# Transposed tiles of wout stored in pairs through ScalarE's queue instead of singly through GpSimd's

## What was changed

The stores of `p6_tout` are issued by ScalarE, after every second copy, 256 KB at a time; GpSimd has no part in the stage any more. There are three staging buffers of a pair each. ScalarE waits, before the first copy of a pair, for the store of the pair three before, and before it issues a store for its own copies. The semaphores are S0, S1 and LD instead of G0, G1 and GP.

```diff
-        SQ = ["G0", "G1", "GP"]
+        SQ = ["S0", "S1", "LD"]
...
-        for g in range(256):
-            q = SQ[g % 3]
+        for bt in range(128):
+            q = SQ[bt % 3]
             qn[q] += 1
-            store_cnt[g] = (q, qn[q])
+            store_cnt[bt] = (q, qn[q])
...
             @blk.scalar
             def _(sc):
                 for ci in range(64):
+                    rt, ch = divmod(ci, 4)
                     for u in range(4):
                         g = 4 * ci + u
+                        bt = g // 2
                         sc.wait_ge(self.sems["PE"], PEn(g))
-                        if g >= 2:
-                            q, n = store_cnt[g - 2]
+                        if u % 2 == 0 and bt >= 3:
+                            q, n = store_cnt[bt - 3]
                             sc.wait_ge(self.sems[q], c0[q] + 16 * n)
                         psb = (self.PS_C if g % 2 == 0
                                else self.PS_D).ap().bitcast(BF16)
-                        tsb = self.bap(2 * (TSB + (g % 2) * 256), [[1, 512]])
+                        tsb = self.bap(2 * (TSB + (bt % 3) * 512 + (u % 2) * 256),
+                                       [[1, 512]])
                         sc.copy(tsb, psb[:, 0:512]).then_inc(self.inc("AC", 1), 1)
-
-            @blk.gpsimd
-            def _(gp):
-                for ci in range(64):
-                    rt, ch = divmod(ci, 4)
-                    for u in range(4):
-                        g = 4 * ci + u
-                        gp.wait_ge(self.sems["AC"], ACn(g))
-                        oc0 = ch * 16 + 4 * u
-                        dst = bass.AP(self.TOUT, rt * 1048576 + oc0 * 16384,
-                                      [[128, 128], [16384, 4], [1, 128]])
-                        self.dma(gp, dst,
-                                 self.bap(2 * (TSB + (g % 2) * 256),
-                                          [[128, 4], [1, 128]]),
-                                 SQ[g % 3])
+                        if u % 2 == 1:
+                            sc.wait_ge(self.sems["AC"], self.cnt["AC"])
+                            oc0 = ch * 16 + 4 * (u - 1)
+                            dst = bass.AP(self.TOUT, rt * 1048576 + oc0 * 16384,
+                                          [[128, 128], [16384, 8], [1, 128]])
+                            self.dma(sc, dst,
+                                     self.bap(2 * (TSB + (bt % 3) * 512),
+                                              [[128, 8], [1, 128]]),
+                                     SQ[bt % 3])
```

## The computation

```python
x = x + attn(layernorm(x), ...)                   # 16 heads, causal
x = x + ffn(layernorm(x), norm_w, w_gv, w_out)
# ffn:
def _weight_quant(w):
    s = jnp.clip(jnp.mean(jnp.abs(w)), 1e-05)
    return jnp.clip(jnp.round(w / s), -1.0, 1.0) * s
def _bitlinear(x, w):
    return jnp.einsum('bsd,od->bso', _act_quant(x), _weight_quant(w))
h = _rmsnorm(x, norm_w)
value, gate = jnp.split(_bitlinear(h, w_gv), 2, axis=-1)   # w_gv (16384, 2048)
h = value * silu(gate)
return residual + _bitlinear(h, w_out)                      # w_out (2048, 8192)
```

## Where the time went without the edit

| what | value |
|---|---|
| time before, median of 2 executions | 8138.13 us (8022.35 to 8253.92) |
| the profiled execution: its time | 7818.07 us |
| the profiled execution: span of the slowest core (core 2) | 7816.5 us |
| spans of the 8 cores | 7732.9 to 7816.5 us |
| mean granted TensorE clock | 0.813 to 0.821 of full |
| busy over the span | TensorE 64%, VectorE 29%, ScalarE 19%, GpSimd 8% |
| ScalarE copies of the stage (line 1343) start from, to | 6158.2, 6782.6 us |
| granted TensorE clock from 6150 to 6780 us | 0.50 |
| GpSimd's issues of stores to TOUT, 256 of 128 KB | 219.6 us, 862 ns each |
| ScalarE's issues of stores of 256 KB in an earlier stage (Kscr) | 326 ns, 2.7 us to landing |
| SyncE's issues of loads of 128 KB from TOUT in the last stage | 360 ns, 3.0 us to landing |

### Profiler output for the unedited kernel

How to read it: one execution, slowest core, us unless ns; L and a number is a source line. 1 busy time by engine, 2 the same in 40 slices (tenths; PEclk the granted TensorE clock), 3 DMA queues, 4 the chain that set the end, 5 groups by cost and what they waited for, 6 DMA issues and landing times. The chain is left out here.

```text
span 7816.5 us, 63705 instructions; the slowest of 8 cores (7732.9 to 7816.5 us)
## 1 busy us (share of the span) xinstructions
PE 5034.9 (64%) x21575; PEld 2404.4 (31%) x21894; DVE 2299.5 (29%) x2917; ACT 1508.8 (19%) x2439; POOL 590.1 (8%) x876
## 2 busy tenths in 40 slices
PE   1666249997888666767777627777788322217676
PEld 1222124443333343334333213333333111113222
DVE  4100440001111231123331164444444233463310
ACT  4555320000000121022221022222222122210000
POOL 0111000001111000000000000000000133200000
PEclk9888569998999878878888859999977655557899
DMA  7999421111111111211111233333331345325555
GB/s 225 289 312 317 142 66 48 53 36 44 42 43 40 58 57 59 71 66 49 49 37 54 81 129 120 118 120 117 119 108 60 125 156 160 109 71 133 131 121 126
DMA packets 544586, 832.74 MB, mean 107 GB/s; under 512 B 305936, under 2 KB 389008, under 8 KB 487312
## 3 DMA queue, kind: packets, MB, share of 16 engines
q1 hardware_dynamic: 468368, 501.45, 21.2%
q0 software_dynamic: 62080, 302.05, 11.6%
q10 hardware_dynamic: 13824, 25.17, 0.9%
HBM read 702.66 MB, written 125.83 MB: 106 GB/s over the span
## 5 line engine op out<-in xcount | busy, mean ns | idle before, releaser
L1189 PE MATMUL PS_A<-AF 128*128 128x512 bf16 x1929 | 796.0, 413 | 142.9 <-DVE RMX L1176 83.0
L1195 PE MATMUL PS_B<-AF 128*128 128x512 bf16 x2048 | 842.8, 412 | 15.0 <-DVE RMX L1176 6.0
L841 PE MATMUL PS_C<-AF 128*128 128x512 f32 (+3 forms) x768 | 415.7, 632 | 344.2 <-ACT AF L912 341.7
L595 PE MATMUL PS_D<-AF 128*128 128x512 bf16 x2257 | 530.9, 394 | 147.7 <-ACT AF L615 144.6
L1547 PE MATMUL PS_SC<-AF 128*128 128x512 bf16 x2002 | 530.6, 415 | 106.6 <-DMA AF<-TOUT 69.2
L595 PE MATMUL PS_C<-AF 128*128 128x512 bf16 x2258 | 526.7, 392 | 107.1 <-ACT AF L615 71.8
L690 PE MATMUL PS_C<-AF 128*128 128x512 bf16 x1506 | 344.0, 386 | 147.7 <-DVE AF L665 146.1
L178 ACT ACTIVATE AF<-AF 128x2048 f32<-128x2048 f32 x192 | 366.4, 1909 | 280.0 <-DMA AF<-wgv 186.5
L1324 PE MATMUL PS_C<-C_idb,AF 128*128 128x128 bf16 x512 | 74.8, 300 | 486.6 <-ACT AF L1343 465.5
L595 PEld LDWEIGHTS PS_D<-AF 128*128 128x128 bf16 x2304 | 231.3, 101 | 442.1 <-issue 190.9
L808 PE MATMUL PS_SC<-AF 128*128 128x512 f32 (+1 forms) x640 | 314.1, 627 | 77.2 <-DMA AF<-Qscr 53.1
(11 more groups left out here) (158 smaller groups left out, 5822.5 us busy)
## 6 DMA issues: line engine op xcount, KB each, us to landing
AF<-wgv POOLq DMA_DIRECT2D x128, 1024.0 KB, 8.7
AF<-wgv SPq DMA_DIRECT2D x128, 1024.0 KB, 5.0
AF<-wout POOLq DMA_DIRECT2D x64, 1024.0 KB, 7.7
AF<-wout SPq DMA_DIRECT2D x64, 1024.0 KB, 5.1
AF<-TOUT SPq DMA_DIRECT2D x512, 128.0 KB, 3.0
AF<-wo SPq DMA_DIRECT2D x128, 256.0 KB, 5.9
HMID<-AF POOLq DMA_DIRECT2D x128, 256.0 KB, 2.6
TOUT<-AF POOLq DMA_DIRECT2D x256, 128.0 KB, 2.7
```

The costliest lines, as they stand in the source:

```text
L595: _pe_last = te.matmul(ps, self.bap(2 * wb[h % 2] + c * 128, [[1, 128]]), self.bap(2 * xb + c * ncols + grp * 512, [[1, 512]]), start=(c = ...
L841: te.matmul(self.PS_C.ap()[:, qlo * 128:512], self.af(VB0 + (h % 3) * 2048 + kt * 128, 128), self.af(PTB0 + (kt % 2) * 512 + qlo * 128, 51 ...
L1189: te.matmul(self.PS_A.ap(), self.bap(2 * AQ1T + c * 1024 + qt * 128, [[1, 128]]), self.bap(2 * (TT0 + mp * 8192) + c * 512, [[1, 512]]), s ...
L1195: _l = te.matmul(self.PS_B.ap(), self.bap(2 * AQ1T + c * 1024 + qt * 128, [[1, 128]]), self.bap(2 * (TT0 + mp * 8192 + 4096) + c * 512, [[ ...
```

## A guess before measuring

The DMA engines were to bound each chunk: 3.4 + 4 x 0.69 = 6.2 us, taken as 6.5, so 416 us for the stage, a gain of about 208. From 8040 us this gave 7830 us, range 7560 to 8140.

## Measured

Change in run time: -3.5%.

The changed kernel took 7716.84 us in the median of 12 executions, the kernel before 8062.08 us in the median of 10. The ratio is 0.965, with a 95% interval of 0.959 to 0.971, so the change makes the kernel 3.5% faster. In some executions of either kernel the cores of one die, or of both, ran at a lower granted clock; the ratio leaves those out and the medians don't, which is why the medians differ by 345 us and the stage of the change by only 251.

The account below looks back on a forecast made before the run.

Parts of the forecast that it names:

- this wait: In the stage turning wout into transposed tiles, ScalarE's copies wait 465.9 + 15.4 us for stores to TOUT; mostly removed.
- The new limit: In each chunk of the stage, the DMA engines bound: 3.4 + 4 x 0.69 = 6.2 us, above ScalarE's 3.3 us.
- The mis-sized term: Stores of the stage on a hardware queue: 256-byte packets at 21.6 ns, 32 per engine, 0.69 us per 128 KB.
- The allowance for incomplete overlap: In each chunk of the stage, 6.2 us of DMA time was taken as 6.5 us, 416 us for the stage.
- The forecast gain of 208 us: The stage was to go from some 624 us to 416 us, with the stages behind it keeping their work.
- The way to the other side: Stage's 256-byte writes cost four times 21.6 ns: chunk 14.5 us, stage 928 us, kernel 8440 us; slower by over 2%, chance 0.18.
- The base: Whole kernel before: 8040 us, taken from between the profiled 7818 us and the timed median of 8138 us.

## Looking back

### Why the prediction was right, and where its sizes were off

The prediction said 7830 us, in a range of 7560 to 8140, faster by over 2% as the likeliest case. The measured median is 7717 us and the ratio 0.965.

**The main cause.** Before the change two stores of 128 KB at most were under way, and ScalarE waited 481 us of the stage's 645 for them to land. With three buffers of 256 KB the stage took 394 us. The kernel before with nothing changed but six single buffers instead of two, GpSimd still issuing 128 KB at a time, took 344 us in the stage. So it is depth, the bytes under way while ScalarE goes on, that made the kernel faster. The prediction named this wait and rightly expected it to go for the most part: 191 us of it were left.

How the cycle looked before, in the timeline of core 2 (start us, us, engine, line; idle before and its releaser):

```profile
6404.56 0.59 ACT L1343 COPY AF<-PS_C 128x512 bf16<-128x512 bf16 x1 [4.76 <-DMA TOUT<-AF]
6405.04 0.59 ACT L1343 COPY AF<-PS_D 128x512 bf16<-128x512 bf16 x1
6405.68 1.50 POOL L146 DMA_DIRECT2D TOUT<-AF  x2 [4.11 <-ACT AF L1343]
6408.45 0.59 ACT L1343 COPY AF<-PS_C 128x512 bf16<-128x512 bf16 x1 [2.82 <-DMA TOUT<-AF]
```

Two copies, two issues, then nothing until a store has landed. In the changed kernel, core 4, while stores land in time:

```profile
6320.50 0.59 ACT L1346 COPY AF<-PS_C 128x512 bf16<-128x512 bf16 x1 [0.59 <-PE PS_C L1324]
6320.98 0.59 ACT L1346 COPY AF<-PS_D 128x512 bf16<-128x512 bf16 x1
6321.65 0.37 ACTq L146 DMA_DIRECT2D TOUT<-AF  x1
6322.17 0.59 ACT L1346 COPY AF<-PS_C 128x512 bf16<-128x512 bf16 x1 [0.59 <-PE PS_C L1324]
```

A pair passes every 1.67 us, which is 3.3 us in a chunk. The prediction had 3.3 us and rightly took it as no limit.

**The new limit was named rightly.** It said that each of the 64 chunks, one load of 1 MB and its stores, would be bounded by the DMA engines, with 3.4 us for the load and 2.8 us for the stores. Measured are 0.563 x 392 / 64 = 3.45 us for the load and 0.382 x 392 / 64 = 2.34 us for the stores, 5.8 us in all, or 370 us for the stage. With six buffers of 256 KB instead of three the stage took 367 to 370 us, on the core with 370 us at a share of the engines of 1.01. With three buffers, but pieces of 2 KB instead of 256 bytes, it went under that sum, to 347 us.

**The mis-sized term.** The prediction charged 0.69 us for a store of 128 KB: 32 packets for each engine at 21.6 ns. It had the 21.6 ns from all packets of SyncE's queue in 500 us of the last stage and took them for packets of 256 bytes. They are not all of that size: the same queue also loads HMID and X1scr there, in larger ones. In stretches in which that queue loads nothing but TOUT, its rows are these, first of the kernel before (core 2, 7480 to 7530 us), then of the changed one (core 4, 7343 to 7403 us), each with packets, MB and share of the 16 engines:

```profile
q1 hardware_dynamic: 22844, 5.67, 50.0%
q1 hardware_dynamic: 29511, 7.33, 53.7%
```

A packet costs 0.500 x 50 x 16 / 22844 = 17.5 ns, and 0.537 x 60 x 16 / 29511 = 17.5 ns after. The stores' packets took 0.382 x 392 x 16 / 132766 = 18.0 ns, so a store of 128 KB costs 0.58 us. That makes a chunk 0.4 us cheaper. Writes in 256-byte packets thus cost nearly what such reads cost, as the prediction assumed, and the trace of the kernel before already showed what such reads cost. The allowance for incomplete overlap, 0.3 us, was near: 394 / 64 = 6.15 us less 5.8 leaves 0.35.

Together the stage took 394 us instead of the expected 416. The forecast gain of 208 us also set two different lengths against each other: 416 us has all 64 loads in it, while the 624 us of the kernel before counted from its first copy, and from its first load the stage took 645 us. The gain is 251 us where 208 were forecast; 22 us of the difference come from the new length and 21 us from the old one.

**What it lumped together.** It credited the gain to the depth, to leaving GpSimd and to half as many transfers at once. The runs take them apart. Stores of 256 KB from three buffers with GpSimd issuing took 368 us, 26 us less than with ScalarE. ScalarE as the issuer with the two old buffers took 547 us, 98 us less than GpSimd. Half as many transfers were no gain in themselves: with GpSimd issuing and the same bytes under way, stores of 128 KB took 344 us. So the new issuer helps when each cycle waits for a landing (a store of 128 KB lands 2.1 us after ScalarE's issue and 2.7 us after GpSimd's) and costs when the DMA engines are nearly full: its 256-byte packets take 150 us of their time, and the software queue's combined ones 110 us. The prediction did charge this cost, 0.69 us for a store against 0.46, but did not draw the conclusion that GpSimd's queue with the same depth would be faster.

The Trainium skill, "DMA: Bandwidth & Descriptors", section "Issuing engine by pattern", says that the hardware path (sync, scalar) is generally faster than GpSimd's. The runs agree for the latency of one store (2.1 us against 2.7) and disagree for this strided store at full load (394 us with ScalarE issuing, 368 us with GpSimd), and there the measurement decides. The section "Specifications" of the same page puts the smallest transfer for full line rate at 512 B. This case agrees in direction: the same 33.5 MB took 150 us of the engines in 256-byte pieces and 88 us in 2 KB pieces.

**The way to the other side.** The prediction's rival was that such writes cost far more than reads; at four times 21.6 ns the kernel would take 8440 us. That sum adds the stage's 304 us to 8138 us; from 8040 us, the base of the forecast, it gives 8344. Four times was not needed either: by the prediction's own terms the stage gets no faster from (9.8 - 3.4) / 4 = 1.6 us for a store on, or 50 ns for a packet. The stores' packets cost 18.0 ns, beside 17.5 for such loads.

**The base.** The predicted time started from 8040 us, between the profiled execution and the median of two. The median of ten came to 8062 us, near that. The predicted 7830 lay 113 us above the 7717 measured, and 43 us of this are the gain in the stage. The other 70 are no part of the mechanism: the medians differ by 345 us, 94 more than the stage gained. The fastest executions, 7765.85 and 7505.81 us, differ by 260 us. So what bears out the prediction is the stage and its limit, and not how near the two medians lie.

### What to carry to other kernels

When the engine that fills a buffer waits for its store to land, count the bytes under way before changing who issues: more buffers, with nothing else changed, gave all of the gain here. Once the stores overlap, add up the DMA engines' time per piece of work, load and store, from the queues' shares; that sum is the next floor, and short pieces in HBM on a hardware queue raise it (150 us against 88 here). Before taking the cost of a packet from such a share, see that the stretch holds packets of one size. A queue that is good for latency need not be the one that is good at full load, so each should be tried with the depth in place.

### What the runs showed that was not expected

- ScalarE can be held in the issue of a store. The first stores of the stage come while the loads of 1 MB that fill the six buffers are landing (their packets took 98.9% of the engines from 6112 to 6130 us), and the third issue took 11.49 us instead of 0.37. The timeline of ScalarE in the changed kernel, core 4:

```profile
6127.02 0.59 ACT L1346 COPY AF<-PS_D 128x512 bf16<-128x512 bf16 x1
6127.69 11.49 ACTq L146 DMA_DIRECT2D TOUT<-AF  x1
6142.48 0.59 ACT L1346 COPY AF<-PS_C 128x512 bf16<-128x512 bf16 x1 [14.87 <-DMA TOUT<-AF]
```

- With six buffers of 256 KB ScalarE idles 170.4 us in 56 places behind its own issues, so an engine that computes pays when its issues are held up. With GpSimd issuing from three such buffers its longest issue took 1.9 us, and ScalarE waited behind none. Where the hold-up arises was not tried.
- The software queue sends a strided store of 128 KB in 48 packets, 2.7 KB on average (12288 for 256 stores). ScalarE's queue has one for each 256-byte piece and 16 more: 133120 for 128 stores of 1024 pieces, in the run with six pair buffers.
- The same load packets cost more of the engines' time when stores compete: 0.315 x 639 = 201 us for the 64 loads in the kernel before and 0.563 x 392 = 221 us after. Which resource they share was not tried.
